# A layer norm's subtraction and multiplication as one VectorE instruction per tile and batch, with GpSimd's share moved to VectorE

## The diff under test

Each of VectorE's pairs of `tensor_tensor` becomes eight `tensor_scalar` instructions of 112 x 64, one per image, that subtract and multiply at once with the mean and the reciprocal deviation as per-partition scalars. VectorE does so for all seven tiles; GpSimd's part, its two semaphores and the copy that released it are gone. GpSimd keeps its adds.

```diff
-            if k < DVE_N:
-                eng.wait_ge(t_ready, (2 * q + h) * DVE_N + k + 1)
-            else:
-                eng.wait_ge(t_ready_p, (2 * q + h) * (NT - DVE_N) + k - DVE_N + 1)
+            eng.wait_ge(t_ready, (2 * q + h) * NT + k + 1)
...
-            def norm(q, h, src):
-                place = ORDER.get((q, h), (q, h))
-                pool.wait_ge(mean_set, 2 * place[0] + place[1] + 1)
-                for k in range(DVE_N, NT):
-                    t = T[:, k, 8 * h:8 * h + 8, :]
-                    mean, rstd = (v[:, h, 8 * k:8 * k + 8].unsqueeze(2).broadcast_to([TT, 8, CH]) for v in (MEAN, RSTD))
-                    link(g_.tensor_tensor(t, src[:, k, 8 * h:8 * h + 8, :], mean, ALU.subtract))
-                    g_.tensor_tensor(t, t, rstd, ALU.mult).then_inc(t_ready_p, 1)
...
-            def normalise(h, src, k0, k1):
-                mean, rstd = (v[:, h, :].rearrange("p (k b) -> p k b", b=8).unsqueeze(3).broadcast_to([TT, NT, 8, CH])
-                              for v in (MEAN, RSTD))
-                t = T[:, :, 8 * h:8 * h + 8, :]
-                for k in range(k0, k1 + 1):
-                    if k < k1:
-                        chain[0] += 1
-                        v_.tensor_tensor(t[:, k], src[:, k, 8 * h:8 * h + 8, :], mean[:, k], ALU.subtract).then_inc(dve_ch, 1)
-                    if k > k0:
-                        dve.wait_ge(dve_ch, chain[0] - (k < k1))
-                        v_.tensor_tensor(t[:, k - 1], t[:, k - 1], rstd[:, k - 1], ALU.mult).then_inc(t_ready, 1)
+            def normalise(h, src):
+                for k in range(NT):
+                    for b in range(8):
+                        u = 8 * k + b
+                        ins = v_.tensor_scalar(T[:, k, 8 * h + b, :], src[:, k, 8 * h + b, :], MEAN[:, h, u:u + 1],
+                                               RSTD[:, h, u:u + 1], ALU.subtract, ALU.mult)
+                    ins.then_inc(t_ready, 1)
...
                 deviations(h, slice(0, 8 * NT), twice)
-                v_.tensor_copy(LNS[:, 3, 0:1], LNS[:, 4, 0:1]).then_inc(mean_set, 1)
-                normalise(h, src, 0, DVE_N)
+                normalise(h, src)
```

More of the change, by code:

```diff
@@ L59 @@
 ACT_UC = 2
-DVE_N = 5
 def tower(nc, x, w_embed, b_embed, w_gcn, b_gcn, w_tok, b_tok, edges, w_in, b_in, w_out, b_out,
@@ L223, in tower @@
         zt_ev = sem("zt_ev")
-        mean_set = sem("mean_set")
-        t_ready_p = sem("t_ready_p")
         res_b = sem("res_b")
@@ L1062, in mixer_room @@
                 pool.wait_ge(zeroed, 4)
-            def norm(q, h, src):
-                place = ORDER.get((q, h), (q, h))
-                pool.wait_ge(mean_set, 2 * place[0] + place[1] + 1)
-                for k in range(DVE_N, NT):
-                    t = T[:, k, 8 * h:8 * h + 8, :]
-                    mean, rstd = (v[:, h, 8 * k:8 * k + 8].unsqueeze(2).broadcast_to([TT, 8, CH]) for v in (MEAN, RSTD))
-                    link(g_.tensor_tensor(t, src[:, k, 8 * h:8 * h + 8, :], mean, ALU.subtract))
-                    g_.tensor_tensor(t, t, rstd, ALU.mult).then_inc(t_ready_p, 1)
             for h in range(2):
-                norm(0, h, RES)
                 if h == 0:
                     mixer_room()
-                pool.wait_ge(t_ready, (h + 1) * DVE_N)
+                normed(pool, 0, h, NT - 1)
                 rv = RES[:, :, 8 * h:8 * h + 8, :]
@@ L1101, in last_norm @@
             def last_norm(h):
-                norm(5, h, RES)
-                for k in (DVE_N - 1, NT - 1):
-                    normed(pool, 5, h, k)
+                normed(pool, 5, h, NT - 1)
                 for k in range(NT):
@@ L1127, in _ @@
                     last_norm(0)
-                norm(1 + l, h, T)
             b2_added(0)
```

## The computation

```python
def _layernorm(x, axis=-1, eps=1e-05):
    m = jnp.mean(x, axis=axis, keepdims=True)
    v = jnp.var(x, axis=axis, keepdims=True)
    return (x - m) / jnp.sqrt(v + eps)
...
    def _ssm_layer(h, A, B, C, D):
...
        y = jax.nn.gelu(y, approximate=False) + h
        return _ln(y)
...
    h = _L0_tok_ref(x, ...)                       # 16 x 784 tokens x 64 channels
    h = h + _L0_attn_ref(_layernorm(h, axis=-1), ...)
    h = h + _L0_ffn_ref(_layernorm(h, axis=-1), ...)
```

## The kernel as it stood

| what | before |
|---|---|
| runs | 776.24 us median (774.59, 776.24, 785.16) |
| span of the profiled execution | 787.8 us; the profile gives no other time for that execution, and the record's slowest run took 785.16 us |
| busy: TensorE / VectorE / ScalarE / GpSimd | 693.3 / 503.9 / 251.7 / 231.1 us |
| share of the chain that ended last | TensorE 75%, VectorE 17%, issue 4% |
| one mixer step, 421 to 459 us | TensorE 36.86 of 38.00 us busy, VectorE 26.02, granted clock 1.00 |
| around the first norm, 240 to 275 us | TensorE 21.89 of 35.00 us busy, VectorE 31.01, granted clock 0.76 |
| around the norms of the last step, 600 to 665 us | TensorE 45.14 of 65.00 us busy, VectorE 56.50, granted clock 0.80 |
| the end, 665 to 788 us | TensorE 105.04 of 123.00 us busy, VectorE 79.12, granted clock 0.96 |

### One profiled run, no edit

How to read it: one execution, slowest core, us unless ns; L and a number is a source line. 1 busy time by engine, 2 the same in 40 slices (tenths; PEclk the granted TensorE clock), 3 DMA queues, 4 the chain that set the end, 5 groups by cost and what they waited for, 6 DMA issues and landing times.

```text
span 787.8 us, 11359 instructions
## 1 busy us (share of the span) xinstructions
PE 693.3 (88%) x4209; PEld 566.5 (72%) x4209; DVE 503.9 (64%) x1493; ACT 251.7 (32%) x731; POOL 231.1 (29%) x192
## 2 busy tenths in 40 slices
PE   4799996898987599999999999999998397989895
PEld 3565664898977487797978797878787266766675
DVE  4446463554548888337857595759477997915776
ACT  2414210030311210372534334343523363433340
POOL 6000000000001352433434343425342643260135
PEclk9879799898999599899999999999999778999997
DMA  8744000000000200002000100200000000000007
GB/s 174 164 110 103 21 0 2 2 1 2 2 2 1 47 2 0 1 2 47 1 1 16 33 1 1 37 11 1 15 1 1 0 2 0 2 1 0 1 18 148
DMA packets 35528, 19.19 MB, mean 24 GB/s; under 512 B 33640, under 2 KB 33960, under 8 KB 35464
## 3 DMA queue, kind: packets, MB, share of 16 engines
q1 hardware_dynamic: 35176, 18.07, 10.6%
q0 software_dynamic: 288, 0.27, 0.4%
HBM read 11.45 MB, written 3.21 MB: 19 GB/s over the span
## 4 chain that ended last, share of the span: by engine, by line
PE 75%; DVE 17%; issue 4%; SPq 1%; ACT 1%; DMA 1%; DVEq 0%
PE PS L682 12%; PE PS L669 12%; PE PS L599 8%; PE PS L591 6%; PE PS L573 5%; PE PS L510 5%; PE PS L500 5%; PE PS L644 5%; PE PS L817 5%; DVE POS L1272 3%; PE PS L807 3%; PE PS L491 2%; PE PS L692 2%; DVE BIG L1307 2%; DVE BIG L1304 2%
## 5 line engine op out<-in xcount | busy, mean ns | idle before, releaser
L1272 DVE BATCH_NORM_STATS2 POS<-BIG 112x6 f32<-112x64 f32 x672 | 91.0, 211 | 34.8 <-POOL BIG L1124 33.7
L1124 POOL TENSOR_TENSOR BIG<-BIG,XTB 112x512 f32<-112x512 f32 x56 | 71.8, 1282 | 134.9 <-ACT XTB L949 134.9
L669 PE MATMUL PS<-UC,CM 128*128 128x112 f32 x448 | 100.1, 387 | 4.3 <-DVE UC L1371 4.3
L949 ACT ACTIVATE XTB<-PS,ZT 112x64 f32<-112x64 f32 x448 | 96.1, 348 | 23.1 <-PE PS L599 22.9
L682 PE MATMUL PS<-UC,XS 128*64 128x112 f32 x448 | 100.2, 388 | 0.0
L644 PE MATMUL PS<-IDENT,BIG 112*128 112x112 f32 x392 | 61.0, 299 | 35.8 <-DVE BIG L1307 27.9
L669 PEld LDWEIGHTS PS<-UC,CM 128*128 128x128 f32 x448 | 87.7, 206 | 5.7 <-DVE UC L1371 5.6
L682 PEld LDWEIGHTS PS<-UC,XS 128*64 128x64 f32 x448 | 65.2, 152 | 23.2 <-issue 2.5
L644 PEld LDWEIGHTS PS<-IDENT,BIG 112*128 112x128 f32 x392 | 46.0, 161 | 47.4 <-DVE BIG L1307 31.4
L1071 POOL TENSOR_TENSOR BIG<-BIG,MEAN 112x512 f32<-112x512 f32 x24 | 34.8, 1450 | 103.6 <-DVE LNS L1317 103.6
L591 PE MATMUL PS<-BAND,BIG 112*128 112x168 f32 (+2 forms) x384 | 57.3, 315 | 7.5 <-issue 7.5
(11 more groups left out here) (188 smaller groups left out, 1019.3 us busy)
## 6 DMA issues: line engine op xcount, KB each, us to landing
XS<-in_x SPq DMA_DIRECT2D x16, 588.0 KB
CM<-R SPq DMA_DIRECT2D x8, 448.0 KB, 6.8
out<-BIG SPq DMA_DIRECT2D x14, 196.0 KB, 3.2
POS<-in_pos SPq DMA_DIRECT2D x1, 392.0 KB, 6.3
R<-in_L_ffn_w SPq DMA_DIRECT2D x4, 64.0 KB, 2.2
out<-BIG SPq DMA_DIRECT2D x2, 112.0 KB, 2.9
out<-BIG SPq DMA_DIRECT2D x2, 84.0 KB, 2.1
CM<-in_L_attn_Bm SPq DMA_DIRECT2D x2, 64.0 KB, 5.4
```

Of the source, the lines that this page charges most:

```text
L669: last = mm(PS[:, 6, 0:TT], RW[:, p, :], UCF[:, HP * N * h + LC - 1 - p:HP * N * (h + 1):LC], start=(p == 0), stop=(p == LC - 1))
L949: ins = nc.scalar.activation(GEL[:, n % 2, CH * b:CH * b + CH], PS[0:TT, n % 2, CH * b:CH * b + CH], ACT.Gelu, bias=ZT[:, s % 2, k, b:b + 1])
L1124: g_.tensor_tensor(tv, tv, GEL[:, u % 2, :].rearrange("p (b c) -> p b c", b=8), ALU.add).then_inc(gel_used, 1)
L1272: ins = v_.bn_stats(ST[:, h, 8 * k + b, :], src[:, k, 8 * h + b, :])
```

## Timing with the edit

Run time went up by 2.1%.

The changed kernel takes 791.87 us (median of 4 runs, 790.26 to 797.21) against 779.36 us for the kernel before (4 runs, 774.59 to 785.16). The ratio is 1.0206, with a 95% interval of 1.0136 to 1.0275: it is slower by 1.4 to 2.8%.

A forecast was written before the change was run, and what follows sets the result against it. TensorE bounds the mixer steps; gains come only where it waits for the norm's tiles (27.9 us). About 4 us at the first norm plus 6 in the last step make 10, about zero at 190 ns; taking 9 gives 767 us, range 758 to 776.

The forecast's parts named there:

- the price of one instruction: VectorE's 56 normalising instructions per norm: 128 ns each, 190 ns as upper estimate, so 7.2 to 10.6 us per norm.
- The sentence on the other side: Two scalars add 63 ns each; three norms lose about 4.5 us each, about 788 us; slower by over 2% had chance 0.05.
- the three norms on TensorE's way: First norm and last step's two: at 128 ns about 4 us gained at the first, about 6 us in the last step.
- GpSimd's absence: In the norm's stretch GpSimd's instructions, beside which VectorE's ran at about 1.45 us instead of 0.6, are gone.
- The early first tile: At TensorE's wait for a norm: first tile some 2.5 us earlier at 128 ns; at 190 ns it pays for the late last.
- Hidden in the mixer steps: In the mixer steps TensorE is busy 36.86 of 38 us, so what VectorE saves there is hidden.
- the collision that was to vanish: In the last step, where a GpSimd add collides today, VectorE gains about 1.5 us more.

## Looking back

### Why the prediction was wrong

It forecast 767 us, 9 less than the 776.24 then known for the kernel before, with a range of 758 to 776. The kernel took 791.87.

**The main cause.** Each per-partition scalar read adds 60 ns to a VectorE instruction, and the change issues 112 such reads for each half of the images that it norms (7 tiles x 8 images x 2 scalars). With two scalars one of the 56 instructions takes 223 ns, with one 163, with two constants 102, all at the same shape. One half's normalisation, called a norm here, so took 12.49 us, against 9.41 before and 8.44 as plain subtract-and-multiply pairs without GpSimd. From the first normalisation to the end the kernel took 514.68, 527.46 and 537.96 us with none, one and two scalars. With the fusion undone and GpSimd's share still on VectorE it took 769.08 us, 23 us less than the changed one (26 us if each is set against the kernel before in its own series); from the first normalisation on, the traces put the fusion's cost at 18.03 us.

**The step that failed: the price of one instruction.** The prediction took 128 ns, the pace of the statistics instruction of the same shape, as the likely price and 190 ns as the upper one: "A per-partition scalar may cost more". The price of a scalar was taken from two other instructions (751 against 688 ns, so 63); it came near the measured 60, though those two differ in more than the scalar and no run shows what makes up their difference. It was counted once where the new instruction has two, and only in the upper price. The base was too high as well: without scalars the instruction runs at 102 ns, not 128. With both put right it is 102 + 2 x 60 = 222 ns, or 12.4 us per norm. Two scalars on the 128 ns base, 128 + 2 x 63 = 254 ns, could have been had from the rows and would have pointed the right way. The sentence on the other side did count both scalars; it came to 250 ns, 14 us per norm and 788 us (its own terms, 776.24 + 3 x 4.5, make 790). That this lies near the measured time is in part luck: the last tile of a norm came 3.08 us later and not 4.5, the stretches of the three norms on TensorE's way lost 1.51 and 4.25 us and not 13.5, and 4.04 us of the traced loss came in two stretches for which it had no term.

**GpSimd's absence: right.** The prediction said that VectorE's pairs ran at about 1.45 us instead of 0.6 beside GpSimd, and that this would go. With pairs on all seven tiles and no GpSimd they ran at 603 ns throughout, and seven tiles took 8.44 us where five had taken 9.41. From the first normalisation on, the move alone was worth 8.24 us in the traces; the fusion spent that and 9.79 us more.

**The early first tile: right, but worth less than thought.** It came 1.93 us after the start instead of 3.64. It was said to pay for a late last tile at a price of 190 ns. At 223 ns tiles follow each other by 1.79 us, TensorE waits 0.78 us at each, and the last tile comes 3.08 us later than before.

**Hidden in the mixer steps: right for five steps, not for all.** Five steps took 189.26 us before and after, and also in the four kernels with one half of the change undone or with constants for scalars. In the second step, though, the longer normalisation pushed VectorE's own copies back and TensorE waited 1.17 us for them, with a lower granted clock behind the wait; that stretch grew by 2.44 us. Where VectorE's part was shorter, those copies started 11.67 to 11.74 us after the normalisation did, so 12.49 us is too long for that place; with pairs on all seven tiles, one scalar or constants the stretch did not grow. VectorE's slack there was smaller than the 38 us step with 26 us of VectorE's work suggested.

**The three norms on TensorE's way.** Instead of about 4 us gained at the first norm, 1.51 were lost, and instead of about 6 gained at the last two, 4.25. Of these 4.25 us TensorE was idle for 2.02 more; the rest is longer work at a mean granted clock of 0.86 instead of 0.89, for which the prediction had no term. In the second of the last two, one GpSimd add of 2.12 us stretched the 56 instructions from 12.6 to 14.4 us, so the collision that was to vanish remained.

The Trainium skill, "VectorE: DVE Perf Modes", section "The TRN2 errata — SBUF-src ops pay a fixed extra latency per instruction", says that the latency of SBUF lies between instructions, so that a large tile pays it once and many small ones pay each time, and it advises tiles of 512 elements or more. An estimate by that page's table, (58 + 64/2) cycles at 0.96 GHz, is 94 ns for the form without scalars; with two constants it took 102. That many small instructions are dear as such, this case does not bear out: 56 with constants took 5.72 us, less than the 8.44 us of the 14 wide ones. The scalars made the difference.

Something stays open. The runs put the loss at 1.4 to 2.8%, that is 10.6 to 21.4 us, and the trace from the first normalisation on at 9.79 us. The stretch ahead of it, which the change leaves alone, ended between 242.88 and 259.63 us in the six traces, later where the clock granted to TensorE ahead of it was lower (0.95 down to 0.90). This scatter is larger than the difference; why the clock differed there, and whether the scatter hides a further part of the loss, was not settled. Nor do the runs show why an instruction pays 60 ns per scalar.

### What to carry to other kernels

Before two wide instructions are fused into many narrow ones with per-partition scalars, price the narrow one in full: base plus one scalar price for every scalar, times the count. Here 56 x (102 + 2 x 60) ns is 12.4 us, against 14 x 603 ns = 8.4 us for the pairs that the fusion was to improve on. And split a change that does two things: in the traces taking GpSimd out of the way was worth 8.24 us, and the fusion in the same change cost 18.03.

### What the runs showed of the hardware

- A per-partition scalar costs a VectorE instruction 60 ns, and two cost twice that: starts lie 102, 163 and 223 ns apart with none, one and two, at 112x64 f32 from SBUF to SBUF. Nothing of it was hidden behind the instruction ahead.
- VectorE and GpSimd stood in each other's way in both directions. A fused instruction of 305 ns (median) lasted up to 2.09 us when a GpSimd add of 2.12 us ran, and with five fused tiles on VectorE and two left to GpSimd, 40 fused instructions took 11.89 us instead of 8.92. Pairs of two-input instructions gave both outcomes. With pairs on all seven tiles the same add, 2.1 us elsewhere, took 4.46 us, and the pairs kept their 0.60 us. In the kernel before, a VectorE multiplication of 0.68 us lasted 2.56 us beside it:

```profile
655.03 2.58 POOL L1114 TENSOR_TENSOR BIG<-BIG,BROW 112x896 f32<-112x896 f32 x1 [0.50 <-ACT BIG L979]
...
655.61 2.56 DVE L1307 TENSOR_TENSOR BIG<-BIG,RSTD 112x512 f32<-112x512 f32 x1
```

  The Trainium skill, "SBUF — State Buffer", section "Who interferes with whom", says that the two engines share a port pair under an exclusive lock, that a VectorE instruction with two SBUF inputs contends with a GpSimd instruction that reads SBUF, that `tensor_scalar` can take the pair in a two-port mode, and that the order of issue decides who blocks. The traces agree in that either engine was held, VectorE for a whole GpSimd instruction (2.09 and 2.56 us).
- Moving two tiles from GpSimd to VectorE made VectorE's own part shorter (8.44 us for seven tiles, 9.41 for five), since beside GpSimd its instructions had run at 1.45 us.
